# The first head's row of scores spread in parts of 1024 and 330 columns instead of 512 and 842

### What does this kernel compute?

```
x = x + _L2_gnn_ref(h, ...)                     # attention with a top-p cut, then a layer norm
h = jnp.maximum(_layernorm(x, axis=-1), 0.0)
# _L3_gnn_ref(h, adj, ...):
Wh = jnp.einsum('nf,hfd->hnd', x, W)
e_src = jnp.einsum('hnd,hd->hn', Wh, a1)
e_dst = jnp.einsum('hnd,hd->hn', Wh, a2)
e = jax.nn.leaky_relu(e_src[:, :, None] + e_dst[:, None, :], ALPHA)
e = jnp.where(adj[None] > 0, e, NEG)
att = jax.nn.softmax(e, axis=-1)
h = jnp.einsum('hnm,hmd->hnd', att, Wh)
```

### What was edited?

The constant that parts head 0's row goes from 512 to 1024 columns, and the first part's maxima wait for two spreads instead of one. Tiles 4 to 7 become a group of scores of their own: they are kept, turned into rows, copied and spread between the other tiles' work, in an order written out for TensorE and ScalarE. What is left for the end are tiles 8, 9 and 10.

```diff
-CUT = 512
+CUT = 1024
+SCORE_GROUPS = ((0, 4), (4, 8), (8, 10), (10, NT))
...
-            e.wait_ge(S["ed_row"], 2)
+            e.wait_ge(S["ed_row"], 3)
             e.dma_start(rows_dram[0:8, :], QKT[0:8, :]).then_inc(S["rows_out"], 16)
...
             def keep_ed(first, last):
-                e.wait_ge(S["ed_turned"], 1 + (first > 0))
+                e.wait_ge(S["ed_turned"], 1 + (first > 0) + (first >= CUT))
...
-            keep_ed(0, CUT)
+            keep_ed(0, 512)
...
             h4(3, 9, 10)
+            keep_scores(4, 8)
             keep_h4(8)
+            keep_ed(512, CUT)
             root_of(1, 10)
             keep_h4(9)
-            keep_scores(4, 10)
+            keep_scores(8, 10)
             h4(4, 10, NT)
...
-                    e.wait_ge(S["ed_wide"], 1)
+                    e.wait_ge(S["ed_wide"], 2)
                     maxima(wide, 0, CUT, Dst[0])
                     e.wait_ge(S["ed_wide"], 3)
-                    e.wait_ge(S["scores_kept"], 3)
+                    e.wait_ge(S["scores_kept"], len(SCORE_GROUPS))
                     maxima(wide, CUT, N, Dst[2])
...
             def turn_ed(t):
-                e.wait_ge(S["scores_kept"], 1 + (t >= 4) + (t >= 10))
+                e.wait_ge(S["scores_kept"], sum(t >= first for first, _ in SCORE_GROUPS))
...
             def spread_ed(c):
                 a, z = CHUNKS[c]
-                e.wait_ge(S["ed_row"], 1 + (c > 0))
+                e.wait_ge(S["ed_row"], c + 1)
...
-            score_tiles(range(LATE_TURNS[-1] + 1, NT - 1))
+            score_tiles(range(4, 8))
+            turn_h4(8)
+            for t in range(4, 8):
+                last = turn_ed(t)
+            last.then_inc(S["ed_turned"], 1)
+            turn_h4(9)
+            spread_ed(1)
+            score(8)
+            score(9)
             turn_h4(NT - 1)
-            for t in range(LATE_TURNS[-1] + 1, NT - 1):
+            for t in range(8, NT - 1):
                 turn_ed(t)
             score(NT - 1)
             turn_ed(NT - 1).then_inc(S["ed_turned"], 1)
-            spread_ed(1)
             spread_ed(2)
```

### What did one profiled run look like?

One profiled execution on the slowest core, in us unless ns is written; L12 is line 12 of the kernel. 1 busy time (PEld: TensorE's weight loads), 2 busy tenths in 40 slices (PEclk: granted clock), 3 DMA queues, 4 the chain that ended last, 5 costly groups with the idle time before them and its releaser, 6 DMA issues.

```text
span 1675.2 us, 13547 instructions
## 1 busy us (share of the span) xinstructions
PE 1388.2 (83%) x4001; PEld 673.8 (40%) x4001; DVE 1430.3 (85%) x2116; ACT 1110.4 (66%) x1751; POOL 666.7 (40%) x489
## 2 busy tenths in 40 slices
PE   6999999976999960677799999889899006998998
PEld 3444444542444430354344444444464003444443
DVE  6654666579999999996999999998979999898973
ACT  3301215348999999974799999999737005778762
POOL 0000002204656666520356665554000007999950
PEclk9999999998999985798899999889989557999999
DMA  7702232010012100000201111210406111121201
GB/s 289 267 0 69 104 120 87 18 69 1 0 35 69 52 1 0 1 0 1 85 1 35 36 51 35 83 77 18 138 36 206 36 65 61 40 74 60 67 22 66
DMA packets 30032, 103.69 MB, mean 62 GB/s; under 512 B 4961, under 2 KB 5857, under 8 KB 29833
## 3 DMA queue, kind: packets, MB, share of 16 engines
q1 hardware_dynamic: 29960, 102.86, 17.6%
HBM read 96.99 MB, written 5.86 MB: 61 GB/s over the span
## 4 chain that ended last, share of the span: by engine, by line
PE 41%; DVE 24%; issue 15%; POOL 12%; ACT 8%; DMA 0%; SPq 0%; ACTq 0%; DVEq 0%; POOLq 0%
PE ps L1461 12%; POOL arena L485 11%; DVE arena L1341 8%; PE ps L1488 5%; PE ps L1708 4%; DVE arena L1144 4%; PE ps L1535 4%; PE ps L1557 3%; DVE ps L1144 3%; PE ps L1765 2%; PE ps L1505 2%; DVE ps L1257 2%; PE ps L1806 2%; ACT arena L602 1%; ACT arena L594 1%
## 5 line engine op out<-in xcount | busy, mean ns | idle before, releaser
L1461 PE MATMUL ps<-arena 128*128 128x512 f32 x858 | 377.7, 596 | 13.0 <-ACT arena L672 11.7
L1144 DVE SCALAR_TENSOR_TENSOR arena<-arena 128x1354 bf16<-128x1354 f32 x182 | 294.8, 1622 | 0.6
L471 POOL TENSOR_SCALAR arena<-arena 128x1 f32<-128x1 f32 x192 | 180.7, 941 | 262.5 <-ACT arena L594 261.0
L594 ACT ACTIVATE arena<-arena 128x1354 bf16<-128x1354 f32 x192 | 273.5, 1424 | 9.7 <-POOL arena L465 3.7
L602 ACT ACTIVATE arena<-arena 128x1354 bf16<-128x1354 f32 x192 | 270.8, 1410 | 0.0
L485 POOL TENSOR_TENSOR arena<-arena 128x1354 f32<-128x1354 f32 x68 | 219.7, 3269 | 94.0 <-DVE arena L1424 94.0
L1144 DVE SCALAR_TENSOR_TENSOR ps<-arena 128x1354 f32<-128x1354 f32 x154 | 251.2, 1631 | 0.8 <-DVE arena L1159 0.3
L1461 PEld LDWEIGHTS ps<-arena 128*128 128x128 f32 x858 | 163.3, 191 | 215.4 <-issue 199.0
L472 POOL TENSOR_SCALAR arena<-arena 128x1 f32<-128x1 f32 x192 | 238.3, 1241 | 18.6
L1806 PE MATMUL ps<-arena 128*128 128x512 f32 x528 | 209.1, 555 | 18.4 <-ACT arena L886 11.4
L1557 PE MATMUL ps<-arena 128*128 128x512 f32 (+2 forms) x568 | 188.3, 483 | 17.4 <-ACT arena L680 12.8
(11 more groups left out here) (198 smaller groups left out, 1819.1 us busy)
## 6 DMA issues: line engine op xcount, KB each, us to landing
arena<-adjT_blocks SPq DMA_DIRECT2D x44, 704.0 KB, 4.1
arena<-score_rows SPq DMA_DIRECT2D x23, 677.0 KB, 4.2
arena<-adj_rows SPq DMA_DIRECT2D x22, 704.0 KB, 4.2
arena<-adjT_rows SPq DMA_DIRECT2D x22, 704.0 KB, 5.5
arena<-L_gnn_U SPq DMA_DIRECT2D x4, 1024.0 KB, 9.1
x_spill<-arena SPq DMA_DIRECT2D x1, 2816.0 KB, 9.1
arena<-x_spill SPq DMA_DIRECT2D x1, 2816.0 KB, 10.8
arena<-x SPq DMA_DIRECT2D x1, 2048.0 KB, 10.9
```

Of the source, the lines that this page charges most:

```text
L471: step(e.tensor_scalar(ge[:, c], signs[:, c], float(N), mid[:, c], ALU.add, ALU.mult))
L594: e.activation(ACT_SCRATCH[0], E[:, t, :], ACT.Sign, bias=mid[:, t:t + 1], accum_out=signs[:, t:t + 1]).then_inc(S["act_sum"], 1)
L1144: e.scalar_tensor_tensor(out=scratch, in0=E[:, t, :], scalar=mid[:, t:t + 1], in1=E[:, t, :], op0=ALU.is_gt, op1=ALU.mult, accum_out=Fm[:, ...
L1461: last = e.matmul(acc, lhs[:, k, :], rhs[:, k, :], start=(k == 0), stop=(k == NT - 1 and not last_open))
```

### How fast was the old version?

| What | Value |
|---|---|
| median of 3 runs | 1675.99 us |
| profiled execution: its time, and its span | 1677.55 us, 1675.2 us |
| busy share of PE, DVE, ACT, POOL | 83%, 85%, 66%, 40% |
| chain that ended last | PE 41%, DVE 24%, issue 15%, POOL 12%, ACT 8% |
| of that chain, the maxima (L1341) | 8% |
| maxima of the first head | 22 instructions, 1250.4 to 1271.4 us |
| granted TensorE clock, 1236 to 1250 us, and 1250 to 1262 us | 1.00 and 0.54 |

### Did it help?

About level: a run takes 0.21% less time than it did.

The changed kernel takes 1673.32 us, the median of 20 runs (1671.32 to 1675.55), beside 1676.53 us (1674.46 to 1678.62) for the kernel before in as many runs. The ratio is 0.9979, with a 95% interval of 0.9972 to 0.9985: 2.5 to 4.7 us faster.

What follows compares the result with a forecast made beforehand. VectorE was taken to set the path, its 3.66 us wait reaching the end. 3.66 + 11 x 0.011 - 0.2, some 3.6 us less, takes 1675.99 to 1672.4 us, range 1670.4 to 1675.0.

Steps and rivals of the forecast that it cites:

- The main cause: VectorE, head 0's maxima: its 3.66 us idle before the last columns is on the path; a longer first part covers it.
- the case in which columns 512 to 1024 come no earlier than the last: Head 0's maxima on VectorE: all 17.1 us start behind 1260.83, ending at 1277.9, making 1682.5 us; slower had chance 0.03.
- The total of the maxima: VectorE, head 0: nearly unchanged, 1.556 us a pair against 1.567, bringing 11 x 0.011 us.
- The slip of the first part: Head 0's first maxima on VectorE: columns 512 to 1024 spread by about 1249.6 to 1250.4 us; 0.2 us slip allowed.
- The sum: Whole kernel: 3.66 + 11 x 0.011 - 0.2, some 3.6 us less, so 1675.99 becomes 1672.4 us.
- The last columns: TensorE's last spread for head 0: done before 1260.83 us, so there when the first part ends at 1262.8.
- ScalarE's order: ScalarE before the root at 1249.22 us: new copies done at about 1248.7, so VectorE's normalisation isn't held up.

### Why was the prediction right, and which of its steps were not?

It said 1672.4 us, within 1670.4 to 1675.0, for a gain of 3.6 us. The changed kernel took 1673.32 us, and 1672.92 in a second set of runs; the ratio of 0.9979 is a gain of 3.5 us, with an interval of 2.5 to 4.7 (the medians differ by 3.2).

**The main cause.** In the kernel before, VectorE had done the 512-column maxima of the first head at 1257.2 us and sat idle for 3.66 us until TensorE had spread the last 842 columns. With a first part of 1024 columns, spread early, VectorE is at work until 1262.5 to 1263.0, and the last columns come within that time (the last spread was done at about 1258.3 in one trace and 1261.2 in another). The stretch in question begins with eleven turns on TensorE at about 1221 us, behind code that is the same in both kernels, and ends where VectorE starts the second head. With TensorE's clock at the same places it shrank from 50.69 to 47.01 us, by 3.68. The rest of the kernel took 403.1 or 403.2 us in all six traces, so all of it reached the end.

**Neither half of the change gave the gain by itself.** With the new order of TensorE and ScalarE but the old sizes the kernel took 1675.76 us (ratio 0.9996, 0.9986 to 1.0005), no gain that can be told: in its trace VectorE waited 5.31 us ahead of the second part. TensorE's clock was at half speed there. In the changed kernel with the clock at full speed the last columns were spread 37.6 us after the eleven turns began, against 39.5 in the kernel before, so at that speed the order alone may be worth an estimated 1.9 us; no trace shows it, and the interval of its runs reaches a gain of 2.3 us. With the new sizes but the old order it took 1682.88 us (1.0043, 1.0029 to 1.0058): VectorE waited 9.33 us ahead of the first part. The prediction had put the case in which columns 512 to 1024 come no earlier than the last at 1682.5 us. That fits better than its working: in that trace the first part began at 1259.76 us, not at the 1260.83 reckoned with, and the second head started 5.65 us later than before, not 6.5.

**The total of the maxima** was forecast as nearly the same, and it is, but the pitch (from the start of one to the start of the next) was rounded wrongly. From 0.612 us at 512 columns and 0.955 at 842 the prediction took 0.10 us plus 1.0 ns a column; the same two numbers give 1.04 ns a column and 0.08 us. So 1024 columns came at a pitch of 1.145 us ((1261.83 - 1250.38) / 10) instead of 1.125, and 330 at 0.42: 1.566 a pair instead of 1.556 (the prediction's own two figures add up to 1.555), against 1.567 before. The 0.12 us that this term was to bring weren't there. The Trainium skill, page "VectorE: DVE Perf Modes", section "Specifications", gives VectorE's clock as 0.96 GHz, which at one column a cycle would be an estimate of 1.042 ns a column; (1.145 - 0.421) / (1024 - 330) = 1.043 ns agrees.

**The slip of the first part** is the step that didn't hold in each execution. The prediction had columns 512 to 1024 spread by 1249.6 to 1250.4 us, just in time for VectorE at 1250.4, and allowed 0.2 us for a slip. It mixed the two speeds of TensorE: the spread was priced at the full clock (1.12 us), the four turns ahead of it from a row at the low one (two thirds of 1.49 us; they took 0.60 at the full clock and 1.06 at the low). With the full clock the spread was done 28.2 us after the eleven turns began and VectorE was ready at 29.1, so it had no wait. In the execution profiled first the clock fell to half at 1244 to 1245 us, the spread took 2.07 us and was done at 28.9, but VectorE was ready at 27.7 and waited 1.20. It cost nothing in all, because what made VectorE early was a low clock that had ended sooner ahead of it (1224 instead of 1227 us): from the turns to the second head passed 46.88 us in that execution and 47.01 in the other. A spread in bf16 (0.40 us at the full clock) gave 1672.71 us beside 1672.92, no difference that can be told.

**The sum** was 3.66 us for the wait, 0.12 for the maxima and 0.2 off for the slip. At the full clock the last two came to about 0.01 and nothing; that they nearly cancelled is luck. Of the 0.9 us between 1672.4 and 1673.32, somewhat more than half comes from the kernel before, whose median was 1675.99 us in the 3 runs that the prediction started from and 1676.53 in 20.

**The last columns** were to be there before 1260.83 us, earlier than in the kernel before. At the low clock their spread ended at about 1261.2, later than before; only the time by which VectorE came to want them, 1262.98, made that harmless.

**ScalarE's order** held where the clock was full. The prediction had ScalarE done with the new copies at about 1248.7 us, ahead of the square root for the last tile's normalisation, so that VectorE isn't held up. They were done at about 1247.8, and VectorE's wait for that root stayed at 0.27 us; at the low clock ScalarE came to the root late, and VectorE waited 0.51.

### What carries over to other kernels?

When an engine waits between two parts of the same work, look at whether the first part can be made longer: the work stays the same, only its cut moves, and the wait is covered up to the length that is shifted. The larger first part needs its data early, so the cut and the order of the producers belong together: here the larger part alone cost 0.4%, the order alone gave nothing that could be told, and both together gave 0.2%. And a wait in one trace that depends on TensorE's granted clock is worth a second trace before it is counted as a loss.

### What wasn't expected of the hardware

TensorE's clock fell and rose at different places in different executions, behind code that was the same. After a stretch of turns and 16-column scores it was at 0.50 (1.2 GHz) in all six traces from 1221 us on; it was back at 1.00 (2.4 GHz) near 1224 us in two of them and between 1226 and 1228 in four. In the same two it fell again within 1244 to 1245 us, in turns and scores once more, and in the four not before 1250; of those four, two ran the old order there and two the new. The Trainium skill, page "TensorE: Matmul & The Clock Gate", section "Part 1: The HAM clock gate", says that the gate watches activity in a free-running window that doesn't start with the kernel, so that the point of change varies from run to run. That the point varies these traces show, at the places told above; that such a window is the reason they do not show. The effects nearly cancelled here: where the clock rose near 1224 us, VectorE was ready for the maxima 27.7 us after the start of the turns instead of 29.1, but the half speed ahead of the spread and in it held the changed kernel's first part back until 29.0.
